# The ternary feed-forward stage as one unrolled block, with rounding in ScalarE's evictions and skewed steps

**Trace summary.** How to read it: one execution, slowest core, us unless ns; L and a number is a source line. 1 busy time by engine, 2 the same in 40 slices (tenths; PEclk the granted TensorE clock), 3 DMA queues, 4 the chain that set the end, 5 groups by cost and what they waited for, 6 DMA issues and landing times. The chain is left out here.

```text
span 2403.6 us, 36040 instructions
## 1 busy us (share of the span) xinstructions
PE 1561.1 (65%) x11817; PEld 1165.1 (48%) x11850; DVE 1349.9 (56%) x3174; ACT 809.0 (34%) x1436; POOL 476.2 (20%) x476
## 2 busy tenths in 40 slices
PE   2999469996078846945885342368846999972072
PEld 1555357775056525843652230357744777752041
DVE  2444444553457734764774787476664666667710
ACT  1555135453046631213663230122213555430020
POOL 0000022220200001742000230047740000000075
PEclk8999779998579975977998556579987999985586
DMA  1000022221432230132320000301130000013054
GB/s 48 14 13 0 17 50 63 65 68 38 67 81 75 61 110 26 52 70 66 77 72 10 0 0 0 120 26 52 53 100 11 1 0 0 1 64 106 5 113 75
DMA packets 164292, 112.40 MB, mean 47 GB/s; under 512 B 19245, under 2 KB 156660, under 8 KB 163262
## 3 DMA queue, kind: packets, MB, share of 16 engines
q1 hardware_dynamic: 145682, 77.20, 12.4%
q0 software_dynamic: 13328, 20.99, 3.9%
q10 hardware_dynamic: 5148, 12.50, 1.6%
HBM read 48.63 MB, written 25.95 MB: 31 GB/s over the span
## 5 line engine op out<-in xcount | busy, mean ns | idle before, releaser
L2311 ACT ACTIVATE bil_pr<-psum,bil_nm 128x256 f32<-128x256 f32 x256 | 107.5, 471 | 133.0 <-DVE bil_nm L2339 133.0
L2339 DVE TENSOR_REDUCE bil_nm<-psum 128x2 f32<-128x512 f32 x128 | 88.2, 689 | 96.7 <-PE psum L2217 96.4
L2217 PE MATMUL psum<-bil_ut,bil_tq 128*128 128x256 f32 x512 | 134.3, 386 | 0.0
L2659 POOL DMA_INDIRECT ec_xg<-ec_tokens,ec_idx_u x32 | 31.5, 985 | 507.6 <-DVE ec_idx_u L2638 498.1
L233 PE MATMUL psum<-tok_feat,w 101*101 101x512 f32 x256 | 119.4, 617 | 10.1 <-ACT tok_hid L287 9.9
L1254 DVE TENSOR_REDUCE l0mha_nm<-psum 128x2 f32<-128x512 f32 x128 | 87.2, 689 | 43.2 <-PE psum L1015 42.7
L1254 DVE TENSOR_REDUCE l1mha_nm<-psum 128x2 f32<-128x512 f32 x128 | 87.1, 688 | 43.3 <-PE psum L1015 42.8
L798 DVE TENSOR_REDUCE win_nm<-psum 120x8 f32<-120x960 f32 x64 | 72.8, 1159 | 66.3 <-PE psum L526 64.7
L719 POOL TENSOR_TENSOR win_parts<-win_qk,win_zero 128x512 bf16<-128x512 f32 x16 | 16.6, 1038 | 463.6 <-ACT win_qk L652 463.6
L2217 PEld LDWEIGHTS psum<-bil_ut,bil_tq 128*128 128x128 f32 x512 | 92.8, 192 | 17.1 <-issue 6.9
L1141 ACT ACTIVATE l0mha_pt<-psum 128x512 f32<-128x512 f32 x128 | 76.4, 601 | 64.5 <-PE psum L1027 64.5
(11 more groups left out here) (657 smaller groups left out, 4213.1 us busy)
## 6 DMA issues: line engine op xcount, KB each, us to landing
win_qs<-win_parts SPq DMA_DIRECT2D x96, 64.0 KB, 2.5
win_ks<-win_parts SPq DMA_DIRECT2D x96, 64.0 KB, 2.6
l0mha_qs<-l0mha_parts SPq DMA_DIRECT2D x96, 64.0 KB, 2.7
l0mha_ks<-l0mha_parts SPq DMA_DIRECT2D x96, 64.0 KB, 2.6
l1mha_qs<-l1mha_parts SPq DMA_DIRECT2D x96, 64.0 KB, 2.7
l1mha_ks<-l1mha_parts SPq DMA_DIRECT2D x96, 64.0 KB, 2.6
l2moe_got<-l2moe_out SPq DMA_DIRECT2D x8, 512.0 KB, 7.4
ec_wd<-in_ec_down SPq DMA_DIRECT2D x16, 256.0 KB
```

Source lines behind the costliest of these rows:

```text
L2217: mm = pe.matmul(PS[:, h % 4, q * L:(q + 1) * L], tq[p][:, h, q * P:(q + 1) * P], ut[p][:, :], start=True, stop=True)
L2311: i = act.activation(pr[h % 4][:, q, :], PS[:, h % 4, q * L:(q + 1) * L], ACT.Exp, bias=nm[:, h, q:q + 1])
L2339: dve.tensor_reduce(nm[:, h, :], PS[:, h % 4, :].rearrange("q (j c) -> q j c", j=2), AX.X, ALU.max, negate=True).then_inc(s["mx"], 1)
```

**Old kernel.**

| what | value |
| --- | --- |
| time, median of 3 runs (lowest, highest) | 2400.58 us (2397.29, 2401.72) |
| the profiled execution's own time | 2405.7 us |
| its span in the profile | 2403.6 us |
| mean granted clock of TensorE, as a share of full | 0.82 |
| busy over the whole span: PE, DVE, ACT, POOL | 1561.1, 1349.9, 809.0, 476.2 us |
| first instruction of the stage's first block (SP's load of the up weights) | 1306.44 us |
| last statistics of the stage (L1964) end | 1442.77 us |

**Reference program.**

```python
def _bitlinear(x, w):
    w_scale = jnp.clip(jnp.mean(jnp.abs(w)), EPS, None)
    w_q = jnp.clip(jnp.round(w / w_scale), -1.0, 1.0) * w_scale
    w_eff = w + jax.lax.stop_gradient(w_q - w)
    x_scale = 127.0 / jnp.clip(jnp.max(jnp.abs(x), axis=-1, keepdims=True), EPS, None)
    x_q = jnp.clip(jnp.round(x * x_scale), -128.0, 127.0) / x_scale
    x_eff = x + jax.lax.stop_gradient(x_q - x)
    return jnp.einsum('bsi,oi->bso', x_eff, w_eff)
...
h = _bitlinear(x, w_up)            # 128 -> 512
h = jax.nn.relu(h)
h = _ste_round_clamp_int8(h)       # round, clip to -128..127
return _bitlinear(h, w_down)       # 512 -> 128
```

**Modification.** The two blocks become one, and every loop is written out. Of the tokens only group 0 is prepared ahead of the steps by VectorE; groups 1 to 3 are normalized and scaled on GpSimd, while VectorE takes their maxima and rounds them between its steps. ScalarE's eviction of the up product adds MAGIC as a bias, and a second instruction subtracts it with Relu; the scaling for the next rounding, again with MAGIC as bias, is on ScalarE too. In step `i` each engine treats different batches. Turned activations have one bank of PSUM where they had two. The added code, with unchanged lines around it (what is removed stands in the listing above):

```diff
+        G = 4
+        steps = range(-3, NB + 1)
+        def there(b):
+            return 0 <= b < NB
+        def group(i, ahead):
+            g, r = divmod(i + ahead, G)
+            return g if r == 0 and 0 < g < G else None
...
+                def turn_tokens(g):
+                    pe.wait_ge(s["xq"], g + 1)
+                    if g:
+                        pe.wait_ge(s["xt"], g)
+                    for i in range(8):
+                        mm = pe.transpose(PB[:, 5, i * P:(i + 1) * P], XQ[:, 8 * g + i, :], t.ident16[:, :])
+                    mm.then_inc(s["tr"], 1)
+                def up_product(b):
+                    pe.wait_ge(s["xt"], b // G + 1)
+                    if there(b - 2):
+                        pe.wait_ge(s["y"], b - 1)
+                    for j in two:
+                        mm = pe.matmul(PS[:, 2 * (b % 2) + j, :], XT[:, 2 * b + j, :], upq[:, :],
+                                       start=True, stop=True)
+                    mm.then_inc(s["up_ps"], 1)
+                def turn(b):
+                    pe.wait_ge(s["hq"], b + 1)
+                    if b:
+                        pe.wait_ge(s["ht"], b)
+                    for j in two:
+                        for f in range(KF):
+                            o = (j * KF + f) * P
+                            mm = pe.transpose(PB[:, 4, o:o + P], hq[b % 2][:, j, f * P:(f + 1) * P], t.ident16[:, :])
+                    mm.then_inc(s["htr"], 1)
+                def down_product(b):
+                    pe.wait_ge(s["ht"], b + 1)
+                    if there(b - 2):
+                        pe.wait_ge(s["added"], b - 1)
+                    for j in two:
+                        for f in range(KF):
+                            mm = pe.matmul(PS[:, 6 + b % 2, j * D:(j + 1) * D], ht[b % 2][:, j, f * P:(f + 1) * P],
+                                           downq[:, f, :], start=(f == 0), stop=(f == KF - 1))
+                    mm.then_inc(s["out_ps"], 1)
                 pe.wait_ge(s["sums"], 1)
                 pe.matmul(PS[:, 0, 0:2], ones[:, :], sums[:, :], start=True, stop=True).then_inc(s["sum_ps"], 1)
+                turn_tokens(0)
+                pe.wait_ge(s["weight"], 2)
+                for i in steps:
+                    if there(i + 3):
+                        up_product(i + 3)
+                    g = group(i, 5)
+                    if g is not None:
+                        turn_tokens(g)
+                    if there(i):
+                        turn(i)
+                    if there(i - 1):
+                        down_product(i - 1)
             @block.scalar
             def _(act):
+                def tokens(g):
                     act.wait_ge(s["tr"], g + 1)
+                    act.activation(XT[:, 8 * g:8 * g + 8, :].rearrange("p i c -> p (i c)"), PB[:, 5, :],
+                                   ACT.Copy).then_inc(s["xt"], 1)
+                def round_up(b):
+                    act.wait_ge(s["up_ps"], b + 1)
+                    if there(b - 2):
+                        act.wait_ge(s["maxed"], b - 1)
+                    for j in two:
+                        i = act.activation(y[b % 2][:, j, :], PS[:, 2 * (b % 2) + j, :], ACT.Identity,
+                                           scale=osc0[:, 2 * b + j:2 * b + j + 1], bias=magic[:, 0:1])
+                    i.then_inc(s["y"], 1)
+                    act.drain()
+                    act.activation(hr[b % 2][:, :, :].rearrange("p j f -> p (j f)"),
+                                   y[b % 2][:, :, :].rearrange("p j f -> p (j f)"), ACT.Relu, bias=magic[:, 1:2])
+                def scale(b):
+                    act.wait_ge(s["xsc"], b + 1)
+                    if there(b - 2):
+                        act.wait_ge(s["hq"], b - 1)
+                    act.drain()
+                    for j in two:
+                        i = act.activation(hs[b % 2][:, j, :], hr[b % 2][:, j, :], ACT.Identity,
+                                           scale=xsc[b % 2][:, j:j + 1], bias=magic[:, 0:1])
+                    i.then_inc(s["scaled_y"], 1)
+                def turned(b):
+                    act.wait_ge(s["htr"], b + 1)
+                    if there(b - 2):
+                        act.wait_ge(s["out_ps"], b - 1)
+                    act.activation(ht[b % 2][:, :, :].rearrange("p j f -> p (j f)"), PB[:, 4, :], ACT.Copy)\
+                       .then_inc(s["ht"], 1)
+                tokens(0)
+                for i in steps:
+                    if there(i + 2):
+                        round_up(i + 2)
+                    g = group(i, 5)
+                    if g is not None:
+                        tokens(g)
+                    if there(i + 1):
+                        scale(i + 1)
+                    if there(i):
+                        turned(i)
...
+            @block.gpsimd
+            def _(pool):
+                for g in range(1, G):
+                    for i in range(8 * g, 8 * g + 8):
+                        u = pool.tensor_scalar(U[:, i, :], t.H[:, i, :], t.MEAN[:, i:i + 1], t.RSTD[:, i:i + 1],
+                                               ALU.subtract, ALU.mult)
+                    u.then_inc(s["u"], 1)
+                    pool.wait_ge(s["token_scale"], g + 1)
+                    n = slice(8 * g, 8 * g + 8)
+                    pool.tensor_tensor(U[:, n, :], U[:, n, :], xsc0[:, n].unsqueeze(2).broadcast_to([P, 8, D]),
+                                       ALU.mult).then_inc(s["scaled"], 1)
...
             @block.vector
             def _(dve):
+                def token_scales(g):
+                    n = slice(8 * g, 8 * g + 8)
+                    if g:
+                        dve.wait_ge(s["u"], g)
+                    dve.tensor_reduce(am0[:, n], U[:, n, :], AX.X, ALU.max, apply_absolute_value=True)
+                    dve.drain()
+                    dve.tensor_scalar(am0[:, n], am0[:, n], EPS, None, ALU.max)
+                    dve.drain()
+                    dve.reciprocal(xsc0[:, n], am0[:, n])
+                    if g:
+                        token_outputs(g)
+                    dve.drain()
+                    dve.tensor_scalar(xsc0[:, n], xsc0[:, n], 127.0, None, ALU.mult).then_inc(s["token_scale"], 1)
+                def token_outputs(g):
+                    n = slice(8 * g, 8 * g + 8)
+                    dve.tensor_scalar(osc0[:, n], am0[:, n], 1.0 / 127, ws[:, 0:1], ALU.mult, ALU.mult)
+                def round_tokens(g):
+                    n = slice(8 * g, 8 * g + 8)
+                    if g:
+                        dve.wait_ge(s["scaled"], g)
+                    dve.tensor_scalar(XQ[:, n, :], U[:, n, :], MAGIC, -MAGIC, ALU.add, ALU.add)\
+                       .then_inc(s["xq"], 1)
+                def quantize(n, w, q):
+                    dve.tensor_scalar(w, w, wi[:, n:n + 1], MAGIC, ALU.mult, ALU.add)
+                    dve.drain()
+                    dve.tensor_scalar(w, w, -MAGIC, 1.0, ALU.add, ALU.min)
+                    dve.drain()
+                    dve.tensor_scalar(q, w, -1.0, None, ALU.max).then_inc(s["weight"], 1)
+                def scales(b):
+                    dve.wait_ge(s["y"], b + 1)
+                    if there(b - 2):
+                        dve.wait_ge(s["scaled_y"], b - 1)
+                    dve.tensor_reduce(am[:, :], y[b % 2][:, :, :], AX.X, ALU.max).then_inc(s["maxed"], 1)
+                    dve.drain()
+                    dve.tensor_scalar(am[:, :], am[:, :], -MAGIC, 127.0, ALU.add, ALU.min)
+                    dve.drain()
+                    dve.tensor_scalar(am[:, :], am[:, :], EPS, None, ALU.max)
+                    dve.drain()
+                    dve.reciprocal(xsc[b % 2][:, :], am[:, :])
+                    dve.tensor_scalar(osc[b % 4][:, :], am[:, :], 1.0 / 127, ws[:, 1:2], ALU.mult, ALU.mult)
+                    dve.drain()
+                    dve.tensor_scalar(xsc[b % 2][:, :], xsc[b % 2][:, :], 127.0, None, ALU.mult)\
+                       .then_inc(s["xsc"], 1)
+                def finish(b):
+                    dve.wait_ge(s["scaled_y"], b + 1)
+                    if there(b - 2):
+                        dve.wait_ge(s["htr"], b - 1)
+                    dve.tensor_scalar(hq[b % 2][:, :, :], hs[b % 2][:, :, :], -MAGIC, 127.0, ALU.add, ALU.min)\
+                       .then_inc(s["hq"], 1)
+                def add(b):
+                    dve.wait_ge(s["out_ps"], b + 1)
+                    for j in two:
+                        i = b * 2 + j
+                        x = dve.scalar_tensor_tensor(t.H[:, i, :], PS[:, 6 + b % 2, j * D:(j + 1) * D],
+                                                     osc[b % 4][:, j:j + 1], t.H[:, i, :], ALU.mult, ALU.add)
+                    x.then_inc(s["added"], 1)
+                    dve.drain()
+                    for j in two:
+                        dve.bn_stats(t.BN[:, b * 2 + j, :], t.H[:, b * 2 + j, :])
...
+                dve.memset(magic[:, 0:1], MAGIC)
```

(94 more changed lines are left out.)

**Forecast.** VectorE was taken to bound preparation and loop before, a TensorE round trip to lengthen the changed steps. Preparation -28 us and loop +13.5 us gave about -15 us: 2385 us, range 2372 to 2395.

**After the run.** Faster: a run takes 0.66% less time than it did.

The changed kernel takes 2387.24 us (median of 7 runs, 2380.46 to 2391.93) against 2401.72 us for the kernel before (7 runs, 2397.29 to 2408.05). The ratio is 0.9934, with a 95% interval of 0.992 to 0.9948: about 14.5 us less. The span of the profiled execution is 2387.8 us.

The account below looks back on a forecast made before the run.

Parts of the forecast that it names:

- both terms: Ternary stage: preparation saves 28 us, the loop loses 13 to 14 us; sum about -15 us.
- loop sum: Changed loop: thirteen steps 81 us, filling 12, draining 8, token groups 9, about 109 us against 96.
- The preparation, 28 us saved: Before the loop: only the first group of eight tiles stays ahead, so the loop starts near 1319, not 1347.
- The token groups' maxima and roundings in the loop, 9 us: Other groups' maxima and roundings, about 2.9 us each, move from preparation into the loop: 9 us given back.
- Filling and draining, 12 and 8 us: Loop time besides the thirteen steps and token groups: 12 us of filling and 8 us of draining.
- The round trip, a step of 6.2 us: Loop: VectorE's add waits for down(i-1), issued behind turn(i), which waits for finish(i); 2.0 us in a 6.2 us step.
- ScalarE's 4.8 us per step: ScalarE's loop work per step: eviction 1.27, Relu about 1.0, scaling 1.27, copy 1.02 and gaps, about 4.8 us.
- The way to a slower kernel: Loop: ScalarE's drains and wait for the turned tile lengthen the step to 7.5 us, 17 us more, giving 2402 us.
- The way to a faster kernel: Loop: if the products were never waited for, steps of 4.8 us would give about 2366 us.
- The clock of TensorE: Loop: at granted clock 0.50, sixteen matmuls take about 1.9 us, with handoffs 2.0 us.

**Why the prediction was right, and which of its terms were off.**

The cause of the measured 14.5 us is the preparation, which is 28.3 us shorter, less 12.3 us that the loop gives back; in the traces the stage went from 136.6 to 120.6 us. The prediction, 2385 us in a range of 2372 to 2395, had both terms, their signs and the reason for the second. Its loop sum (thirteen steps 81, filling 12, draining 8, token groups 9) adds up to 110 us where it says 109; measured were 107.3 us, and part of that nearness is luck, as terms that were too high met terms that were too low. It has the stage start at 1306.2 us where the trace has 1306.44; nothing hangs on that.

- **The preparation, 28 us saved.** It said that the loop could start about 28 us earlier once VectorE prepares only the first of four token groups ahead of it. Counted from the load of the weights, the first up product came after 13.3 in place of 41.7 us. Other kernels take this apart. With only the normalizing loop of the kernel before written out, the preparation took 33.6 us (8.1 less): the loop ran at 0.52 us each, written out it is 0.26 us. With the changed kernel's steps but all four groups prepared on VectorE ahead of them it took 32.2 us. Moving three groups behind the start brought the remaining 18.9 us; without that the kernel took 2397.69 us, 0.9985 of before. So some 8 of the 28 us have nothing to do with groups. The prediction did not separate this part; a later estimate put it at 6.4 us, too low, as it counted the 0.17 us of issue and little of the overlap of neighbours.
- **The token groups' maxima and roundings in the loop, 9 us.** Mis-sized. The first moved group's maximum hides behind the first up product, and its rounding costs 0.6 us. The other two lengthen three steps each, by 2.2, 0.8 and 0.6 us and by 2.0, 0.6 and 0.2 us over the usual 6.04: together between 6 and 7 us. The longest of these steps, 8.27 us, holds this maximum:

```profile
1337.79 1.21 DVE L1927 TENSOR_REDUCE bit_token_am<-bit_u 128x8 f32<-128x1024 f32 x1
```

- **Filling and draining, 12 and 8 us.** From the first up product to the second rounding 13.3 us passed (0.6 of them token work), and from the last but one rounding to the next layer norm 9.2 us. Both were a little too low.
- **The round trip, a step of 6.2 us.** It said that VectorE's add waits behind its own last rounding, because TensorE has the down product queued behind a turning that needs that rounding: 2.0 us in each of thirteen steps. The trace has 6.04 us, 1.98 us of them this wait, and 26.3 us in 13 waits. With only the order of the turning and the down product exchanged on TensorE, the wait for the turning left the path, the loop went from 107.3 to 90.4 us, and the kernel took 2370.76 us.
- **ScalarE's 4.8 us per step.** Too low, with no effect here: two evictions 1.43, Relu 1.15, two scalings 1.52 and copy 1.02 are 5.12 us. The two evictions and the two scalings have both a scale and a bias in tensors, where the old eviction (1.27 us for two) had only a scale. The Trainium skill, page "ScalarE: Activation LUTs", section "What ACT_TABLE_LOAD costs", gives an ACTIVATE 186 ns + 0.833 ns per element, and about 93 ns more for each pointer operand. For 512 elements and two operands that is an estimate of 799 ns; the trace's mean for the scaling is 805 ns. With the TensorE pieces exchanged this sum is what bounds the loop: ScalarE was busy 66.0 of 68 us.
- **The way to a slower kernel, a step of 7.5 us by ScalarE's drains and waits, 2402 us.** It did not come. VectorE's own work does lengthen the step: with the second scaling put back on VectorE a step took 7.00 us and the kernel 2405.65 us. Moving that scaling to ScalarE is thus worth 15.8 us in this order of steps, some 3 us of which come from VectorE and GpSimd working at the same time; without it the change would have brought nothing.
- **The way to a faster kernel, no wait for the products and steps of 4.8 us, 2366 us.** It did not come either, but with the two TensorE pieces exchanged the steps took 5.22 us on average.
- **The steps themselves.** Unrolling, skewing and less work on VectorE together made the loop longer. VectorE's busy share fell from 87% to 62%, and the new wait of 26.3 us in 86 takes more than that. Freed of token work the loop was 98.8 us, still above the 95.0 of before.

The clock of TensorE was taken as 0.50 throughout. It was so in the loop before, but the changed loop had a mean of 0.67 from 1350 to 1390 us. That hardly shortened the ring: five of the six waits in that stretch were 1.98 or 2.24 us, as elsewhere, and one was 1.77 us. The clock stood at full for much of the time in which TensorE idled, and most of its bursts ran at half, as in these two windows:

```profile
1377.40:1379.40 2.00, 0.00 (x0) 0.00 (x0) 1.79 (x5) 2.00 (x4) 0.00 (x0) 1.00 0.00 0
1380.90:1382.80 1.90, 1.88 (x16) 1.84 (x18) 0.00 (x0) 1.83 (x4) 0.00 (x0) 0.50 0.00 0
```

**What to carry to other kernels.**

When steps are skewed over batches, write down for each engine what it issues last in a step and what the next engine issues first after it: a piece whose input has long been there must stand ahead of the piece that waits for this step's last result. Here two lines in TensorE's order made the stage 16.8 us shorter, more than the change itself. Taking work off the bounding engine pays only if the order of work lets the freed time be used; look for a wait that occurs once in each step with the same length. And look for hardware loops around short instructions in a serial preparation first: writing out one around a 0.35 us instruction shortened the stage by 8.6 us, half of what the whole change brought.

**What the runs showed of the hardware.**

- A 128x128 normalizing with two pointer operands on VectorE goes at 0.517 us in a hardware loop and at 0.259 us written out (8.28 us for 32), though each record says 0.345 us. The loop cost more than the 0.17 us that the profile calls issue, since it also took away the overlap of neighbours.
- In this loop TensorE is busy for 40% of the time in bursts of 2 to 3 us, and its granted clock was neither steadily half nor full. The changed kernel had a mean of 0.67 over 40 us of the loop, then 0.50:

```profile
1350.00:1390.00 40.00, 16.48 (x115) 11.66 (x116) 25.06 (x76) 33.26 (x41) 2.30 (x1) 0.67 0.00 1
1390.00:1420.00 30.00, 10.93 (x83) 8.55 (x84) 18.01 (x55) 21.50 (x26) 0.00 (x0) 0.50 0.00 1
```

  The busy share of TensorE is 41% in the first and 36% in the second window; the loop before, busier with 50%, stayed at 0.50. A mean above half did not mean faster products: much of the full clock fell into the gaps between bursts. At 0.50 (1.2 GHz) eight matmuls start 0.83 us after the eight before them, 104 ns each; at the full 2.4 GHz, seen for one burst in the kernel with all token groups prepared ahead of the steps, 0.45 us, 56 ns each. The Trainium skill, page "TensorE: Matmul & The Clock Gate", section "Wait — 56ns, not 53.3ns?", has 106.7 and 55.6 ns from start to start for 128 columns; the trace agrees within 3 ns.
- GpSimd took 6.3 to 7.2 us for eight normalizings that VectorE does in about 2.6. Off the path this cost next to nothing: VectorE never waited for it, though some of VectorE's 128x2 operations took 0.25 to 0.34 us beside it in place of 0.17 to 0.21.
- Work on GpSimd can slow VectorE. Two 128x512 f32 scalings on VectorE took 0.88 us, and 2.52 us both times that GpSimd multiplied 128x1024 f32 (2.1 us) beside them. The runs do not show why, and the rounding of 128x1024 next to them was hardly touched (0.69 to 0.78 us).
